# A spherical-harmonic front end, a gated delta layer and a ternary feed-forward layer on eight cores: another written-out order of stages behind the return of unit 0's orders

## The chip, the cores and the metric

The kernel runs on 8 cores of one Trainium2 chip; each core takes 4 of the 32 fields and shares nothing with the others but the memory. The metric is the device time in microseconds of the slowest core. The median before is 577.09 us.

## The reference, cut to what matters

```python
coeff = complex(x[..., 0], x[..., 1]) * sqrt_eig                # 32 fields, l = 256, m = 257
h = irfft(einsum('nlm,mlk->nkm', coeff, pct), n=512, norm='forward')   # 32 x 256 tokens x 512
...
h = h + gated_delta_net(layernorm(h))   # q, k, v: projection, 4-tap causal conv, silu; gate g and beta;
                                        # S = S*exp(g) + k (v - k S)^T beta, read by q; rms norm, silu gate, projection
h = h + ternary_ffn(layernorm(h))       # w = clip(round(w/s), -1, 1)*s by groups of 128;
                                        # silu(x Wg) * (x Wu), then Wd; inner width 1408
```

## The kernel before, in words

**Units.** A core's 4 fields of 256 tokens are cut in blocks of 128 tokens (2) and pairs of fields (2). A unit is one block of one pair, 256 tokens: units 0 and 1 are block 0 of the two pairs, units 2 and 3 block 1.

**The Legendre sum.** It is done in 64 table steps, written `L` in the order, 32 for each block. A step loads one table of 1 MB and runs 32 matmuls on it. SP issues the loads into a ring of three buffers: load s waits until step s-3 has been summed. Every second step ScalarE copies a bank to `z_stage` (L246), and SP stores it to the tensor z in memory in four pieces (L256) from its one queue, between two loads. ScalarE issues the stores of the last two copies of each block itself.

**The return of the orders.** `z.u` is the point at which ScalarE issues the load of unit u's orders out of z (L811), 512 KB. It waits for the stores of its block; for units 2 and 3 it also waits until PE has done `norm` of the unit before. The load of table 32 waits in SP's program for the return of unit 0. `dft0.u` and `dft1.u` are the Fourier sums on PE (L564), which need it.

**The stages of a unit.** `nx` first norm (VectorE, L1076), `xt` its transposes (L574) and their eviction into a high and a low half (ScalarE L851, VectorE), `k0` to `v1` the six channel jobs of 24 matmuls (L529) with their taps on ScalarE and VectorE (L870, L1160), `ba`, `bb` and `decay` the gates, `sk`, `sq`, `sv` silu on ScalarE, `ss` squares (ScalarE, sums on POOL L1316, L1318), `kk`, `qk` (L642), `norm` (L620), `gk`, `gq` (VectorE L1200), `lb` seven level masks on POOL (L1330), `t0`, `ct1` to `tct6` the triangular inverse by levels (L651, L675, L685, L687), `vt` (L660), `r`, `w0`, `w1`, `o`, `oa`, `og`, `ot`, `h0`, `h1` the read-out and its projection, `gate0`, `gate1` its gate, `cr` conv corrections between blocks on POOL, `ln`, `ny`, `yt` the second norm.

**Weights.** `a` is one of 20 pieces of the attention weights: ScalarE makes the high half (L819), VectorE the low one (L1029), and POOL then issues the load four places further on (L1365). `m` is a piece of the ternary weights, on all engines (on PE L767, L769, two pieces late).

**The feed-forward part.** `F` is one of 44 gate and up jobs (PE L735, 16 matmuls; sums on ScalarE L957, VectorE L1256, POOL L1354), and it also finishes the F before it (silu, product, `hid_hi` on ScalarE, `hid_lo` on POOL L1359). `E` finishes the last. `d` is one down step, six matmuls (L749), which needs `hid_lo` of its own F.

**The order.** The text `ORDER` lists every stage of the program once. Each of the five engines walks the same list and issues its own part of each stage, in that order and never ahead of it; waits are by semaphore. PSUM banks are dealt out by a ring in the order of the list. SP's program is apart: it has the loads and stores of the tables in fixed order, and the outputs at the end.

Of the kernel before, what the change touches and what calls it, by code (L numbers as in the profile page):

```python
# [57 lines left out]

ORDER = """
L m L L setup m L m L L L m L L m m m L m L L m m L L L m m m L L L L m L m m L L L L m L L m L a L L m m a m L a a L a L a a a  # L60
z.0 a dft0.0 a dft1.0 nx.0 L m a L xt.0 a L k0.0 ba.0 L k1.0 L a z.1 sk.0 bb.0 q0.0 q1.0 a L decay.0 sq.0 L v0.0 L v1.0 L ss.0 L a
sv.0 kk.0 L a vt.0 norm.0 gk.0 qk.0 L gate1.0 t0.0 gq.0 L ct1.0 L tct1.0 lb.0 a dft0.1 ct2.0 L a tct2.0 a dft1.1 ct3.0 L nx.1 L
cr.0 gate0.0 tct3.0 xt.1 ct4.0 L k0.1 tct4.0 ba.1 L k1.1 ct5.0 bb.1 q0.1 tct5.0 L q1.1 sk.1 sq.1 L L v0.1 ct6.0 L decay.1 tct6.0
cr.1 v1.1 w0.0 w1.0 L a oa.0 o.0 L ss.1 og.0 L qk.1 kk.1 ot.0 norm.1 gq.1 L lb.1 gk.1 m L sv.1 h0.0 L L t0.1 h1.0 ln.0 m L vt.1
ct1.1 L ny.0 gate0.1 tct1.1 yt.0 ct2.1 z.2 m gate1.1 tct2.1 m dft0.2 dft1.2 ct3.1 tct3.1 F nx.2 ct4.1 tct4.1 xt.2 F ct5.1 ba.2
k0.2 k1.2 sk.2 tct5.1 bb.2 q0.2 q1.2 ct6.1 decay.2 tct6.1 v0.2 F v1.2 w0.1 w1.1 m o.1 kk.2 sq.2 oa.1 qk.2 sv.2 og.1 ss.2 m d
norm.2 z.3 gq.2 gk.2 gate0.2 F m lb.2 dft0.3 d ot.1 m vt.2 r.2 h0.1 d t0.2 m h1.1 ct1.2 F tct1.2 ln.1 dft1.3 gate1.2 ct2.2 F
tct2.2 nx.3 F d ct3.2 xt.3 F tct3.2 d m ba.3 k0.3 bb.3 ct4.2 m k1.3 tct4.2 q0.3 q1.3 d decay.3 v0.3 ct5.2 sk.3 d tct5.2 F sq.3
ny.1 ct6.2 v1.3 tct6.2 d m F w0.2 w1.2 m ss.3 sv.3 F o.2 oa.2 kk.3 lb.3 qk.3 norm.3 d gate1.3 gk.3 og.2 gq.3 ot.2 yt.1 gate0.3 F
h0.2 d t0.3 F d F h1.2 ct1.3 F vt.3 tct1.3 d ct2.3 F ln.2 d tct2.3 F d ny.2 ct3.3 d F tct3.3 d F d F ct4.3 d F tct4.3 F yt.2 ct5.3  # L70
d r.3 tct5.3 F d ct6.3 F d tct6.3 d w1.3 w0.3 F o.3 oa.3 og.3 F d d ot.3 F h0.3 F d F h1.3 d ln.3 F ny.3 d F d F d F yt.3 d d F F
d d F d F d F d F F d d F F d F d d F d E d d
"""


# [1380 lines left out]
```

## Time and profile before

| what | value |
|---|---|
| runs | 577.05, 577.09, 581.24 us; median 577.09 |
| the profiled execution | 577.53 us, of which 575.6 us are the span of its slowest core, core 1 |
| spans of the eight cores | 567.1 to 575.6 us |
| PE busy | 477.9 us, 83% of the span |
| VectorE, ScalarE, POOL busy | 332.3, 295.5, 232.5 us |
| bytes moved | 91.80 MB, 74.73 MB on SP's queue |
| chain that ended last | PE 51%, DMA 21%, DVE 11%, ACT 5% |

The spans and the rows below are of core 1 unless another is named. PE is TensorE, DVE is VectorE, ACT is ScalarE, POOL is GpSimd, SP is SyncE; times in rows are us from the start of the span.

### The profile page before, as it was taken

The page shows a single profiled execution, that of the slowest core. Times are in us where ns is not written, and L with a number is a line of the kernel's source. Part 1 is how long each engine was busy: PE and PEld are TensorE (multiplying, and loading weights), DVE is VectorE, ACT ScalarE, POOL GpSimd, SP SyncE. Part 2 cuts the span into 40 slices and gives each one's busy share as a digit, 9 for nine tenths or more (in the row PEclk, how much of TensorE's full clock was granted, in tenths as well). Part 3 has the DMA queues.
Part 4 walks back from the last instruction along what each step waited for, and adds up shares of the span by engine and source line. Part 5 has one row for each costly group of instructions (what it writes and reads, how often), then busy time and mean ns, then how long its engine had stood idle before and what let it go on. Part 6 is the DMA issues. An engine that isn't in the chain of part 4 may idle for free.

```text
span 575.6 us, 12574 instructions; the slowest of 8 cores (567.1 to 575.6 us)
## 1 busy us (share of the span) xinstructions
PE 477.9 (83%) x4830; PEld 358.2 (62%) x4830; DVE 332.3 (58%) x855; ACT 295.5 (51%) x821; POOL 232.5 (40%) x310
## 2 busy tenths in 40 slices
PE   0336566564879699999899999999999999999996
PEld 0225444443468587877578876688776777566672
DVE  0423532225357525565476988889835676578674
ACT  1025443235237533476356766576735666556773
POOL 2122541224220342007442177662354555366664
PEclk9965555556979899999898999999999999999999
DMA  8999999998699989689420011100000100000101
GB/s 226 335 333 342 329 336 334 331 335 277 205 326 328 323 308 318 236 302 310 171 76 1 2 38 56 38 2 0 2 2 1 38 1 1 37 2 1 37 2 38
DMA packets 19900, 91.80 MB, mean 159 GB/s; under 512 B 3776, under 2 KB 6208, under 8 KB 11520
## 3 DMA queue, kind: packets, MB, share of 16 engines
q1 hardware_dynamic: 14640, 74.73, 39.0%
q0 software_dynamic: 4240, 13.90, 7.1%
q10 hardware_dynamic: 960, 2.36, 1.4%
q8 instruction: 39, 0.64, 0.4%
q14 instruction: 21, 0.17, 0.1%
HBM read 86.78 MB, written 4.19 MB: 158 GB/s over the span
## 4 chain that ended last, share of the span: by engine, by line
PE 51%; DMA 21%; DVE 11%; ACT 5%; issue 4%; POOL 4%; SPq 2%; ACTq 0%; DVEq 0%; POOLq 0%
DMA table<-in_table 20%; PE bank L529 12%; PE bank L735 10%; PE bank L238 8%; PE bank L749 6%; PE bank L642 2%; PE bank L574 2%; DVE ch_k L1160 2%; PE bank L564 2%; PE bank L687 1%; DVE acc_u L1256 1%; SPq L256 1%; PE bank L675 1%; POOL acc_u L1354 1%; DVE ch_v L1160 1%
## 5 line engine op out<-in xcount | busy, mean ns | idle before, releaser
L238 PE MATMUL bank<-table,x_scaled 128*32 128x128 f32 x2048 | 95.6, 343 | 57.8 <-DMA table<-in_table 41.6
L238 PEld LDWEIGHTS bank<-table,x_scaled 128*32 128x32 f32 x2048 | 73.4, 136 | 73.8 <-issue 72.0
L1365 POOL DMA_DIRECT2D w_raw<-in_w_all x49 | 27.4, 559 | 149.4 <-DVE w_below L1043 99.6
L1354 POOL TENSOR_TENSOR acc_g<-acc_g 128x256 f32<-128x256 f32 x44 | 37.1, 843 | 64.1 <-DVE acc_g L1256 63.9
L735 PE MATMUL bank<-yt_hi,w_ternary 128*128 128x256 f16 x264 | 60.1, 274 | 0.9 <-DVE ch_v L1160 0.8
L735 PE MATMUL bank<-yt_lo,w_ternary 128*128 128x256 f16 x264 | 60.0, 274 | 0.0
L246 ACT ACTIVATE z_stage<-bank 128x512 f32<-128x512 f32 x32 | 19.1, 596 | 74.8 <-PE bank L238 74.7
L1256 DVE SCALAR_TENSOR_TENSOR acc_g<-bank,w_scale,acc_g 128x256 f32<-128x256 f32 x88 | 38.4, 478 | 32.6 <-ACT acc_g L957 32.6
L529 PE MATMUL bank<-xt_hi,wa_hi 128*128 128x256 f16 x192 | 52.4, 273 | 0.0
L529 PE MATMUL bank<-xt_hi,wa_lo 128*128 128x256 f16 x192 | 52.3, 273 | 0.0
L529 PE MATMUL bank<-xt_lo,wa_hi 128*128 128x256 f16 x192 | 52.3, 273 | 0.0
L1036 DVE TENSOR_SCALAR w_scale<-w_sum 128x4 f32<-128x4 f32 x33 | 9.7, 295 | 70.8 <-ACT w_above L826 70.5
L957 ACT ACTIVATE acc_g<-bank,w_scale 128x256 f32<-128x256 f32 x88 | 36.9, 471 | 23.6 <-PE bank L735 23.1
L1382 POOL TENSOR_TENSOR w_above<-w_above,w_below 128x512 f16<-128x512 f16 x33 | 38.5, 1168 | 17.4 <-DVE w_below L1043 16.7
L826 ACT ACTIVATE w_above<-w_raw 128x128 f16<-128x128 f32 x132 | 38.8, 299 | 11.6 <-DMA w_raw<-in_w_all 11.6
L1256 DVE SCALAR_TENSOR_TENSOR acc_u<-bank,w_scale,acc_u 128x256 f32<-128x256 f32 x88 | 38.3, 476 | 4.8 <-ACT acc_u L957 4.6
L957 ACT ACTIVATE acc_u<-bank,w_scale 128x256 f32<-128x256 f32 x88 | 36.9, 475 | 8.1 <-POOL hid_lo L1359 7.5
L1354 POOL TENSOR_TENSOR acc_u<-acc_u 128x256 f32<-128x256 f32 x44 | 32.8, 746 | 18.0 <-DVE acc_u L1256 17.9
L1359 POOL TENSOR_TENSOR hid_lo<-acc_u,hid_hi 128x256 f16<-128x256 f32 x44 | 30.2, 687 | 0.8 <-ACT hid_hi L968 0.8
L735 PEld LDWEIGHTS bank<-yt_hi,w_ternary 128*128 128x128 f16 x264 | 26.6, 101 | 6.2 <-DVE ch_v L1160 1.1
L1043 DVE SCALAR_TENSOR_TENSOR w_below<-w_raw,w_half 128x512 f16<-128x512 f32 x33 | 29.2, 884 | 0.0
L735 PEld LDWEIGHTS bank<-yt_lo,w_ternary 128*128 128x128 f16 x264 | 26.0, 98 | 5.1 <-issue 0.7
(212 smaller groups left out, 1166.1 us busy)
## 6 DMA issues: line engine op xcount, KB each, us to landing
table<-in_table SPq DMA_DIRECT2D x64, 1024.0 KB, 9.3
w_raw<-in_w_all POOLq DMA_DIRECT2D x53, 256.0 KB, 7.3
x_in<-in_x SPq DMA_DIRECT2D x1, 2056.0 KB, 12.2
out<-h SPq DMA_DIRECT2D x8, 256.0 KB, 2.1
z<-z_stage SPq DMA_DIRECT2D x112, 16.0 KB
z_tok<-z ACTq DMA_DIRECT2D x3, 512.0 KB, 4.7
dft_sb<-in_dft SPq DMA_DIRECT2D x1, 512.0 KB, 22.3
w_tok<-z ACTq DMA_DIRECT2D x1, 512.0 KB, 9.3
```

The lines of the kernel that those rows point to most:

```text
L238: mm = self.nc.tensor.matmul(out, flat[:, j, m * R:m * R + GROUP], table[:, i, j, :], start=(j == 0 and m > 0), stop=(j == J - 1), tile_po ...
L529: mm = nc.tensor.matmul(out_ap, lhs[a](c), rhs[b](c), start=n == 0, stop=n == 3 * chunks - 1)
L735: mm = nc.tensor.matmul(bank(job, r)[:, sl(at * T, T)], wt[:, n, sl(c * P, P)], y[:, c, :], start=not last, stop=last)
L749: mm = nc.tensor.matmul(bank(job, r)[:, :], a[:, (r * FC + f) % FFN_RING, sl(j * P, P)], b, start=(f == 0 and n == 0), stop=(f == FC - 1 a ...
L826: ins = nc.scalar.activation(above[at][:, sl(c * P, P)], raw_of("m", i)[:, sl(c * P, P)], ACT.Abs, accum_out=w_sum[:, at, c:c + 1])
L957: ins = nc.scalar.activation(acc[kind][:, f_at(f, r) % 2, c, :], bank(job, r)[:, sl(c * T, T)], ACT.Copy, scale=group_scale(f, kind, c))
L1043: nc.vector.scalar_tensor_tensor(by_group(below[i % BELOW_RING][:, :]), w, -1.0, half, ALU.mult, ALU.is_gt).then_inc(compared, 1)
L1256: ins = nc.vector.scalar_tensor_tensor(part, bank(job, r)[:, sl(c * T, T)], group_scale(f, kind, 2 + c), part, ALU.mult, ALU.add)
L1354: nc.gpsimd.tensor_tensor(first, first, second, ALU.add).then_inc(sems[f"{kind}_sum"], 1)
L1359: nc.gpsimd.tensor_tensor(t["hid_lo"][:, at, :], acc["u"][:, f_at(f, r) % 2, 0, :], t["hid_hi"][:, at, :], ALU.subtract).then_inc(sems["hi ...
L1365: pool.dma_start(raw_of(kind, i), w_all[A_PIECES + i if kind == "m" else i]).then_inc(raw_loaded[n % RAW_RING], 16)
L1382: nc.gpsimd.tensor_tensor(tern, tern, below[i % BELOW_RING][:, :], ALU.subtract).then_inc(tern_set, 1)
```

## The change

The words of `ORDER` behind the first two stages of unit 0's Fourier sum are put in another order. The set of words is the same, and so are all instructions, shapes, loads and buffers. Up to `z.0 a dft0.0`, behind the 32nd table step, nothing differs. `z.1` moves from behind the fifth table step after `z.0` to behind the eleventh. These are the stretches of the two orders up to unit 1's `dft0`:

```
before:  z.0 a dft0.0 a dft1.0 nx.0 L m a L xt.0 a L k0.0 ba.0 L k1.0 L a z.1 sk.0 bb.0 q0.0 q1.0 a L
         decay.0 sq.0 L v0.0 L v1.0 L ss.0 L a sv.0 kk.0 L a vt.0 norm.0 gk.0 qk.0 L gate1.0 t0.0 gq.0
         L ct1.0 L tct1.0 lb.0 a dft0.1 ct2.0 L ...
after:   z.0 a dft0.0 dft1.0 L L a nx.0 a xt.0 m k0.0 L a ba.0 a L k1.0 a L L bb.0 q0.0 q1.0 L sq.0 v0.0
         L sk.0 decay.0 v1.0 kk.0 ss.0 L a L a sv.0 qk.0 norm.0 gk.0 L z.1 vt.0 gate1.0 gq.0 t0.0 dft0.1
         L ...
```

Table steps are counted from 0: the first `L` behind `z.0` is L32, the last of all L63. The diff:

```diff
-z.0 a dft0.0 a dft1.0 nx.0 L m a L xt.0 a L k0.0 ba.0 L k1.0 L a z.1 sk.0 bb.0 q0.0 q1.0 a L decay.0 sq.0 L v0.0 L v1.0 L ss.0 L a
-sv.0 kk.0 L a vt.0 norm.0 gk.0 qk.0 L gate1.0 t0.0 gq.0 L ct1.0 L tct1.0 lb.0 a dft0.1 ct2.0 L a tct2.0 a dft1.1 ct3.0 L nx.1 L
-cr.0 gate0.0 tct3.0 xt.1 ct4.0 L k0.1 tct4.0 ba.1 L k1.1 ct5.0 bb.1 q0.1 tct5.0 L q1.1 sk.1 sq.1 L L v0.1 ct6.0 L decay.1 tct6.0
-cr.1 v1.1 w0.0 w1.0 L a oa.0 o.0 L ss.1 og.0 L qk.1 kk.1 ot.0 norm.1 gq.1 L lb.1 gk.1 m L sv.1 h0.0 L L t0.1 h1.0 ln.0 m L vt.1
-ct1.1 L ny.0 gate0.1 tct1.1 yt.0 ct2.1 z.2 m gate1.1 tct2.1 m dft0.2 dft1.2 ct3.1 tct3.1 F nx.2 ct4.1 tct4.1 xt.2 F ct5.1 ba.2
-k0.2 k1.2 sk.2 tct5.1 bb.2 q0.2 q1.2 ct6.1 decay.2 tct6.1 v0.2 F v1.2 w0.1 w1.1 m o.1 kk.2 sq.2 oa.1 qk.2 sv.2 og.1 ss.2 m d
-norm.2 z.3 gq.2 gk.2 gate0.2 F m lb.2 dft0.3 d ot.1 m vt.2 r.2 h0.1 d t0.2 m h1.1 ct1.2 F tct1.2 ln.1 dft1.3 gate1.2 ct2.2 F
-tct2.2 nx.3 F d ct3.2 xt.3 F tct3.2 d m ba.3 k0.3 bb.3 ct4.2 m k1.3 tct4.2 q0.3 q1.3 d decay.3 v0.3 ct5.2 sk.3 d tct5.2 F sq.3
-ny.1 ct6.2 v1.3 tct6.2 d m F w0.2 w1.2 m ss.3 sv.3 F o.2 oa.2 kk.3 lb.3 qk.3 norm.3 d gate1.3 gk.3 og.2 gq.3 ot.2 yt.1 gate0.3 F
-h0.2 d t0.3 F d F h1.2 ct1.3 F vt.3 tct1.3 d ct2.3 F ln.2 d tct2.3 F d ny.2 ct3.3 d F tct3.3 d F d F ct4.3 d F tct4.3 F yt.2 ct5.3
-d r.3 tct5.3 F d ct6.3 F d tct6.3 d w1.3 w0.3 F o.3 oa.3 og.3 F d d ot.3 F h0.3 F d F h1.3 d ln.3 F ny.3 d F d F d F yt.3 d d F F
-d d F d F d F d F F d d F F d F d d F d E d d
+z.0 a dft0.0 dft1.0 L L a nx.0 a xt.0 m k0.0 L a ba.0 a L k1.0 a L L bb.0 q0.0 q1.0 L sq.0 v0.0 L sk.0 decay.0 v1.0 kk.0 ss.0 L a
+L a sv.0 qk.0 norm.0 gk.0 L z.1 vt.0 gate1.0 gq.0 t0.0 dft0.1 L lb.0 ct1.0 L tct1.0 a dft1.1 L nx.1 ct2.0 L tct2.0 gate0.0 ct3.0 L
+tct3.0 xt.1 ct4.0 L tct4.0 k0.1 ct5.0 L ba.1 L k1.1 cr.0 a sk.1 q0.1 L L q1.1 tct5.0 L a sq.1 v0.1 ct6.0 L tct6.0 L bb.1 v1.1 w0.0
+w1.0 oa.0 og.0 ss.1 o.0 L L kk.1 sv.1 L a ot.0 decay.1 lb.1 qk.1 norm.1 gq.1 cr.1 gk.1 L L m h0.0 L t0.1 h1.0 m ct1.1 vt.1 L L
+ln.0 ny.0 gate0.1 tct1.1 yt.0 ct2.1 z.2 m gate1.1 m tct2.1 dft0.2 dft1.2 ct3.1 tct3.1 nx.2 F ct4.1 tct4.1 xt.2 F ct5.1 ba.2 k0.2
+k1.2 sk.2 bb.2 tct5.1 q0.2 q1.2 ct6.1 decay.2 tct6.1 v0.2 F v1.2 w0.1 w1.1 m oa.1 o.1 sq.2 ss.2 m z.3 og.1 d kk.2 sv.2 qk.2 norm.2
+gq.2 gate0.2 lb.2 gk.2 ot.1 m F dft0.3 d m r.2 vt.2 h0.1 d t0.2 m h1.1 ct1.2 ln.1 F tct1.2 dft1.3 gate1.2 ct2.2 F nx.3 tct2.2 F d
+ct3.2 xt.3 F tct3.2 ba.3 k0.3 k1.3 bb.3 ct4.2 m d m tct4.2 q0.3 q1.3 decay.3 v0.3 d ct5.2 sk.3 d tct5.2 F ct6.2 v1.3 sq.3 tct6.2 m
+d F w0.2 ny.1 w1.2 ss.3 m o.2 oa.2 sv.3 kk.3 norm.3 lb.3 qk.3 gk.3 og.2 gq.3 F vt.3 ot.2 d yt.1 gate0.3 F h0.2 d t0.3 d ct1.3 F
+tct1.3 h1.2 F gate1.3 d ct2.3 ln.2 F tct2.3 F d F d ct3.3 F tct3.3 d F ny.2 d ct4.3 d F F tct4.3 d F yt.2 ct5.3 d r.3 F tct5.3 d F
+ct6.3 d tct6.3 d F w1.3 w0.3 F oa.3 d o.3 og.3 d F d ot.3 F h0.3 F d F h1.3 ln.3 d F d ny.3 F d F yt.3 d d F d F F d F d F d F d F
+d d F F d d F F E d d d d
```

## Rows read from the trace of the kernel before

**Rows 1.** The page's 40 slices of 14.4 us: tenths busy, PE and DMA.
```profile
PE   0336566564879699999899999999999999999996
...
DMA  8999999998699989689420011100000100000101
```
**Rows 2.** Busy time by stretch: length, PE, PEld, DVE, ACT, POOL, clock, DMA share, GB/s.
```profile
142.00:167.00 25.00, 19.40 (x144) 11.28 (x137) 10.90 (x26) 7.41 (x20) 6.71 (x11) 0.84 0.75 240
167.00:201.00 34.00, 29.01 (x444) 24.43 (x443) 20.14 (x59) 20.68 (x36) 6.32 (x8) 0.95 1.00 326
201.00:230.00 29.00, 27.96 (x388) 22.61 (x387) 12.52 (x36) 10.14 (x21) 10.31 (x19) 0.99 0.95 313
230.00:260.00 30.00, 30.00 (x413) 24.54 (x409) 18.51 (x60) 17.46 (x32) 1.66 (x3) 1.00 0.74 262
```
**Rows 3.** What PE waited for from 140 us on: us in total, times, longest.
```profile
PE bank L238 <- DMA table<-in_table: 12.0, 5, 3.4
PE bank L236 <- issue: 3.1, 1, 3.1
PE bank L749 <- POOL hid_lo L1359: 2.4, 4, 1.7
...
PE bank L574 <- DVE xn L1076: 0.8, 1, 0.8
```
**Rows 4.** Timeline of ACT: the loads of units 1 and 2 are issued.
```profile
177.32 0.35 ACTq L811 DMA_DIRECT2D w_tok<-z  x1
...
290.18 0.35 ACTq L811 DMA_DIRECT2D z_tok<-z  x1
```
**Rows 5.** The same timeline on core 0: the load of unit 2.
```profile
282.76 0.35 ACTq L811 DMA_DIRECT2D z_tok<-z  x1
```
**Rows 6.** Spans of the cores and their mean granted clock: core 0.
```profile
core 0: 567.1 us, clock 0.906
```
**Rows 7.** Timeline of DVE: a low weight half, and nx.0.
```profile
156.67 0.68 DVE L1029 SCALAR_TENSOR_TENSOR wa_lo<-w_raw,wa_hi 128x512 f16<-128x512 f32 x1
...
161.45 1.00 DVE L1076 TENSOR_SCALAR xn<-h,small_pairs 128x512 f32<-128x512 f32 x2 [0.83 <-POOL small_pairs L1304]
```
**Rows 8.** Timeline of PE: L33 and xt.0.
```profile
164.69 1.94 PE L238 MATMUL bank<-table,x_scaled 128*32 128x128 f32 x32 [1.52 <-DMA table<-in_table]
166.55 1.61 PE L574 MATMUL bank<-cst,xn 128*128 128x128 f32 x8
```
**Rows 9.** Timeline of ACT: a high weight half, and the copy of pair 16.
```profile
163.70 0.62 ACT L819 ACTIVATE wa_hi<-w_raw 128x512 f16<-128x512 f32 x1
166.68 0.60 ACT L246 ACTIVATE z_stage<-bank 128x512 f32<-128x512 f32 x1 [2.36 <-PE bank L238]
```
**Rows 10.** Chain that ended last: start, us, piece; eight transposes, a table step, a channel job.
```profile
227.86 0.88 PE bank L574 x8
...
234.29 1.01 PE bank L238 x32
235.30 2.73 PE bank L529 x24
```
**Rows 11.** DMA issues from 140 to 290 us: queue, count, KB, us to landing.
```profile
table<-in_table SPq DMA_DIRECT2D x32, 1024.0 KB, 8.7
...
z_tok<-z ACTq DMA_DIRECT2D x1, 512.0 KB, 6.0
w_tok<-z ACTq DMA_DIRECT2D x1, 512.0 KB, 9.3
```
**Rows 12.** Timeline of SP's queue: the four stores of one pair.
```profile
177.97 1.96 SPq L256 DMA_DIRECT2D z<-z_stage  x4
```
**Rows 13.** Timeline of PE: xt.2.
```profile
304.61 1.97 PE L574 MATMUL bank<-cst,xn 128*128 128x128 f32 x8 [0.76 <-DVE xn L1076]
```
**Rows 14.** Timeline of PE: the first matmul of the last down step but one.
```profile
569.44 0.39 PE L749 MATMUL bank<-wl_hi,hid_hi 128*128 128x512 f16 x1 [1.74 <-POOL hid_lo L1359]
```
**Rows 15.** Busy time by stretch, columns as in rows 2.
```profile
164.00:168.00 4.00, 3.31 (x40) 2.89 (x40) 0.69 (x1) 1.21 (x3) 2.25 (x3) 0.54 0.97 308
```

## The prediction

> **What bounds the kernel now.** I read the slices of the page first. DMA is busy at 8 or 9 tenths in nearly every slice up to the nineteenth, and from there next to nothing moves, while PE is full: the table loads bound the first 285 us, TensorE the rest [rows 1]. The windows split the middle. From 142 to 167 the DMA share is 0.75, because table 32 waits for the return of unit 0's orders; from 167 to 201 it is 1.00 and PE does 29.0 us of 34; from 201 to 260 PE does 58 of 59 us and the DMA share falls to 0.95 and 0.74 [rows 2]. So before 201 us the tables bound, behind it PE's own queue does. The list of waits confirms it: from 140 us on PE waits 12.0 us for tables in five places and 3.1 us for table 32, and all waits outside the table phase together are 6.2 us (2.4 for hid_lo, three of 0.8, of which one is shown, and some smaller) [rows 3].
>
> The end hangs on one point. Unit 2's orders are asked for at 290.18 us on core 1, and its span is 575.6, so 285.4 us follow. Core 0 asks at 282.76 and its span is 567.1: 284.3 us follow [rows 4 to 6]. What happens behind z.2 is nearly the same everywhere, and the slowest core is slow because its table phase is long. I therefore price two parts: up to z.2, and behind it. PE's total work is unchanged (the diff only permutes words), so only idle time and slow clock count, on PE, and on the DMA queues while they bound.
>
> **Part one, up to z.2.** *The stop before xt.0.* Before, nx.0 stood ahead of L32 and its xn was ready at 162.45, hidden under the tables [rows 7]; PE ran xt.0 straight behind L33, at 166.55 [rows 8]. Now a.9 stands behind L33 and nx.0 behind that. ScalarE must first copy pair 16, which waits for L33 (end 166.63), 0.60 us; then a.9, 0.62 [rows 9]; VectorE then takes a.9's low part, 0.68, and nx.0, 1.00 [rows 7]. Sum with small gaps 3.0: xt.0 starts near 169.6, 3.1 us late, and L34 stands behind k0.0 as well (xt.0, the eviction, and one channel job of 2.73 [rows 10]): L34 ends near 176.0, not 169.2. Load 37 is only issued when L34 is done, so it is 6.8 us late; tables 35 and 36 bridge most of that.
> *What pays it back.* PE had two table waits here, 1.72 us at L39 and 3.26 at L41, in the five above (the others: 3.42 at L31, 1.52 at L33, 2.04 at L61). Walking the new order with 1.01 us for a table step and 2.73 for a channel job [rows 10], and one table 7.5 us behind its issue while few are under way, and 8.7 (the median) when three are [rows 11]: L37 near 184.6 (a wait of 2.3), q0 and q1 to 190.0, L38 191, v0, L39 194.7, decay, v1 and kk.0 to 200, L40 and L41 202, qk, and norm near 205.4 (it waits 1.5 for POOL's sums of squares), L42 206.4. SP's stores of the z rows (1.96 us for four issues [rows 12]) hold loads 39 and 41 back; that is in it. At 206.4 the kernel before had the same work done but for the order. Net 0, bounds -2 (the saturated stretch is also rid of unit 1's 512 KB, 1.5 us at 326 GB/s [rows 2]) and +4.5: the 3.1, and 1.4 for k0.0 partly at the low clock.
> *The return of unit 1's orders.* Before, z.1 went out at 177.32 and dft0.1 used it at 214.6: 37 us of cover [rows 4]. Now ScalarE reaches z.1 behind sv.0, near 205 us, and PE wants it after L42, vt.0, gate1.0 and t0.0: 1.0 + 2.7 + 0.4 behind 206.4, at 210.5. This load took 9.3 us among table loads, unit 0's 6.0 with nothing else [rows 11]. So it lands between 211 and 214.3: PE waits 0.5 to 3.8 us; I take 2.5, as tables 43 to 45 are then under way. Behind the waiting dft0.1 stands L43 and behind that load 46: between L43 and L46 PE has only ct1, L44, tct1, dft1.1, L45 and ct2, 5.4 us, against 6.9 to 8.7 for the load, so 1.2 to 3.3 more; I take 1.5. The 2.04 us at L61 may fall away, as it now has ot, decay, qk, norm and h0 ahead of it: -2. Sum of this paragraph +2, bounds -1.5 and +6.
> The Trainium skill, DMA: Bandwidth & Descriptors, section "Queues, rings and completion order", says that each engine takes turns between the queue rows it has work for. By that the half megabyte would not stand behind the tables and dft0.1 would wait some 0.5 us: by it alone the sum would be 2 us less. The 9.3 against 6.0 us says that the sharing costs 3.3 us all the same [rows 11].
>
> **Part two, behind z.2.** *nx.2 ahead of F0.* VectorE no longer does F0's four sums before it, so PE's wait of 0.8 for xn goes [rows 3], and with it the low clock that followed: xt.2 took 1.97 us there [rows 13] against 0.88 for eight such transposes at the full clock [rows 10], and F1 lost another 0.6. Bounds -0.8 and -2.4; I take -1.6. *lb.2 ahead of F3 and piece 28* on POOL takes up to 0.8 at t0.2 [rows 3]: -0.4. *k0.3 and k1.3 together, ny.1 later:* VectorE's tap chain, for which PE waited 0.8, starts about 1.3 us sooner: -0.3. *The tail.* Before, one down step stands between F43 and E0 and two behind; PE waits 1.74 us for hid_lo [rows 14]. Now F43 has nine down steps ahead of it since yt.3, not ten, so it ends one step of 1.47 us sooner, and four follow. The chain of hid_lo, at its own pace of 3.2 us for one F, allows about 1.3: -1.3. *z.3 ahead of norm.2:* ScalarE then stands for PE's norm.2, with sv.2, gate0.2, m28 and F3's evictions behind it; PE has some 9 us of kk.2, qk.2 and d0 meanwhile, and wants sv.2 only at vt.2, so nothing; without that cover up to 3. z.2 stays covered by the same 9 us of PE work. For such new waits I add +0.6, bounds 0 and +3. Sum -3.0, bounds -5.5 and +1.
>
> **The sum.** +0 +2 -3.0 = -1.0 us. The profiled execution took 577.53 us around a span of 575.6, 0.44 above the median of 577.09; 577.53 - 1.0 - 0.44 gives 576.1.
>
> **Rivals.** *Slower: the two returns of idle time on PE compound.* If z.1 takes its 9.3 us and PE's clock falls in the gap before xt.0, k0.0 goes wholly at 1.2 GHz (+2.7) and xt.0 too; core 1 shows the granted clock at 0.54 between 164 and 168 us [rows 15], where PE had waited 3.1 and 1.5 us, and L33 took 1.94 us [rows 3, 8]. Price: 3.1 + 2.7 + 3.8 + 3.3 = 12.9, less 2 at L61, less 2 to 3 of part two: +8, 585. It decides from the point where dft0.1 waits over 4 us or k0.0 runs at the low clock; one core is enough, since the slowest counts. For it: the clock has already fallen on core 1 there. Against: two idle stretches before it were as long and cost only L33 and xt.0.
> The Trainium skill, TensorE: Matmul & The Clock Gate, section "Part 1: The HAM clock gate", makes the low clock the resting state, which activity lifts; the low rows behind the waits agree. By it a longer gap than before speaks for this rival.
> *Faster: the table phase was short of work, not of tables.* kk.0 now runs ahead of L40 and L41 and fills the 3.3 us wait; z.1 no longer loads the full DMA. If the stop before xt.0 is hidden by table 34, which landed near 164 to 168 us anyway, part one is -4, and with part two at -3.5 the time is 569.5.
> *The move itself does nothing:* z.1 comes early or late without PE's noticing, and only the tail is left, -1.3: 575.8, inside the forecast.
>
> **How the numbers follow.** Tell faster from no change only by over 1%, 5.8 us, about what a measurement of this kernel can tell. The forecast, within 1%: 0.57; the slower rival, or part of it beyond 5.8: 0.23; the faster one: 0.20. The range has to take in a part of both, and reaches from the faster rival to near the slower one: 569.5 to 585.
>
> **What would show it.** In the trace after: xt.0 on PE 2 to 4 us behind the end of L33, and L34 near 176; a wait for z in front of dft0.1 of 0.5 to 4 us and one for a table at L46; no wait for xn at xt.2 and none over 0.5 us at the last down step; z.2 at 291 to 293 on core 1 and 282 to 283 us from there to the end. It is wrong if z.2 comes outside 287 to 297, or if the part behind it changes by more than 4 us.

## The result, and the profile after

The changed kernel takes 583.35 us (median of 7 runs, 582.32 to 585.98) against 578.88 us for the kernel before on the same chip (576.66 to 581.24). The ratio is 1.0087, 95% interval 1.0056 to 1.0119: slower by 5.0 us, nine tenths of a per cent. The forecast was 1.0 us faster than 577.09, the median of the first three of those seven runs of the kernel before; its range, 569.5 to 585, takes in the 583.35, but the sign is wrong. The profiled execution took 582.67 us; the slowest core is now core 7, with a span of 580.7, and the spans reach from 570.2 to 580.7. Rows below are of core 7 unless another is named.

The slices of the page, of 14.5 us each, answer to [rows 1]: PE and DMA. In slices twelve to sixteen the DMA digit is now 7 or 8, where it was 9 in four of five, and the twentieth has 7 for 4: the tables come less densely and end later.

```profile
PE   0346465565768969989999999999999999999996
...
DMA  8999999998787787988720002100000000100001
```

The list of what PE waited for from 140 us on (us in total, times, longest) answers to [rows 3]. Tables fell from 12.0 to 7.9 us (in the mean of the eight cores, up to z.2, from 7.4 to 4.3), and other waits took their place: w_tok (unit 1's orders) 4.3, which was not there before, xn 3.9 instead of 0.8, POOL's sums for norm 1.9 instead of 0.2, and, also new, h at a down step.

```profile
PE bank L238 <- DMA table<-in_table: 7.9, 4, 3.1
PE bank L564 <- DMA w_tok<-z: 4.3, 1, 4.3
PE bank L574 <- DVE xn L1076: 3.9, 2, 2.9
PE bank L236 <- issue: 3.0, 1, 3.0
PE bank L749 <- POOL hid_lo L1359: 2.1, 3, 1.7
PE bank L620 <- POOL z_tok L1318: 1.9, 2, 1.5
...
PE bank L749 <- DVE h L1270: 1.0, 1, 1.0
```

The timeline of PE, cut to the lines that the prediction spoke of, answers to [rows 8]. It holds the stop before xt.0 (2.86 us, and xt.0 at the low clock), k0.0's first and last matmul (170.85 to 175.15, 4.3 us against 2.73 in [rows 10]), L34, L37 with its table wait, norm behind POOL, L42, and dft0.1, which waits 4.25 us and then runs at half the clock: 3.58 us for what took 1.94 before.

```profile
168.28 1.97 PE L574 MATMUL bank<-cst,xn 128*128 128x128 f32 x8 [2.86 <-DVE xn L1076]
...
170.85 0.37 PE L529 MATMUL bank<-xt_hi,wa_hi 128*128 128x256 f16 x1 [0.18 <-issue]
...
174.88 0.27 PE L529 MATMUL bank<-xt_hi,wa_lo 128*128 128x256 f16 x1
175.08 1.08 PE L238 MATMUL bank<-table,x_scaled 128*32 128x128 f32 x32
...
183.37 1.08 PE L238 MATMUL bank<-table,x_scaled 128*32 128x128 f32 x32 [1.77 <-DMA table<-in_table]
...
204.97 0.61 PE L620 MATMUL bank<-cst,z_tok 128*128 128x1 f32 x4 [1.51 <-POOL z_tok L1318]
205.44 0.58 PE L620 MATMUL bank<-cst,w_tok 128*128 128x1 f32 x4
205.95 1.08 PE L238 MATMUL bank<-table,x_scaled 128*32 128x128 f32 x32
...
215.12 3.58 PE L564 MATMUL bank<-dft_sb,w_tok 128*128 128x256 f32 x8 [4.25 <-DMA w_tok<-z]
```

The DMA issues from 140 to 300 us (queue, kind, count, KB, median us from issue to landing) answer to [rows 11]. A table landed sooner in the median, 7.3 us instead of 8.7 on core 1 before; unit 1's orders took 13.4 instead of 9.3. The 4.7 of the z_tok line is the median of two: unit 0's orders took 5.3 and unit 2's, with no table beside them, 4.0.

```profile
table<-in_table SPq DMA_DIRECT2D x32, 1024.0 KB, 7.3
...
z_tok<-z ACTq DMA_DIRECT2D x2, 512.0 KB, 4.7
w_tok<-z ACTq DMA_DIRECT2D x1, 512.0 KB, 13.4
```

The timeline of ACT shows when unit 1's and unit 2's orders are asked for, as [rows 4] did.

```profile
201.67 0.35 ACTq L811 DMA_DIRECT2D w_tok<-z  x1
...
296.25 0.35 ACTq L811 DMA_DIRECT2D z_tok<-z  x1
```

The same on all cores, one profiled execution each:

| means of the eight cores | before | after |
|---|---|---|
| z.2 is issued at, mean | 287.54 | 290.49 |
| z.2 on the latest core | 290.81 | 296.25 |
| from z.2 to the end of the span | 284.50 | 284.50 |
| PE idle, from 7 us behind z.0 to z.2 | 13.1 | 14.9 |
| of the idle time, waits for unit 1's orders | 0 | 1.5 |
| PE time lost to the low clock there (length times the missing share of the granted clock) | 3.6 | 5.8 |
| DMA share there | 0.86 | 0.83 |
| unit 1's load, issue to landing | 9.0 | 11.6 |

In these two executions the whole loss of the mean lies between z.0 and z.2: z.2 is 3.0 us later in the mean of the cores and 5.4 on the latest. The part behind z.2 has the same mean; what hides in that is shown with e4 below. The mean understates the metric: the two cores of a pair (0 and 1, 2 and 3, and so on) ask for unit 2's orders 3.6 to 7.4 us apart before and 6.6 to 7.6 after, and the time is that of the latest core.

### The profile page after: what moved, and what is told of

Same layout as the page of the kernel before. It is cut to its first block, busy times and chain, and to the rows that moved or that the text cites. A ratio compares the mean times of both kernels' runs of the same rounds, so it can differ in the third digit from the quotient of the medians.

```text
span 580.7 us, 12574 instructions; the slowest of 8 cores (570.2 to 580.7 us)
## 1 busy us (share of the span) xinstructions
PE 474.8 (82%) x4830; PEld 355.9 (61%) x4830; DVE 337.7 (58%) x855; ACT 294.7 (51%) x821; POOL 233.4 (40%) x310
## 4 chain that ended last, share of the span: by engine, by line
PE 51%; DMA 23%; DVE 11%; ACT 5%; issue 5%; POOL 3%; SPq 1%; ACTq 0%; DVEq 0%
DMA table<-in_table 19%; PE bank L529 12%; PE bank L735 10%; PE bank L238 8%; PE bank L749 6%; DMA w_tok<-z 2%; PE bank L642 2%; PE bank L574 2%; PE bank L564 2%; PE bank L675 1%; PE bank L687 1%; DVE acc_u L1256 1%; ACT w_above L826 1%; PE bank L685 1%; DVE ch_k L1160 1%
## 5 line engine op out<-in xcount | busy, mean ns | idle before, releaser
L238 PE MATMUL bank<-table,x_scaled 128*32 128x128 f32 x2048 | 93.7, 338 | 52.9 <-DMA table<-in_table 36.9
## 6 DMA issues: line engine op xcount, KB each, us to landing
x_in<-in_x SPq DMA_DIRECT2D x1, 2056.0 KB, 12.2
w_tok<-z ACTq DMA_DIRECT2D x1, 512.0 KB, 13.4
```

The lines of the kernel that those rows point to most:

```text
L238: mm = self.nc.tensor.matmul(out, flat[:, j, m * R:m * R + GROUP], table[:, i, j, :], start=(j == 0 and m > 0), stop=(j == J - 1), tile_po ...
```

## The experiments

All ratios are to the kernel before on the same chip, with 95% intervals. Waits and landing times are of the one profiled execution of each kernel. "The stretch" is the order from z.0 to ba.0.

**Which half holds the loss.** Two kernels join the orders at the last table step, where both have done the same stages: e4 has the changed order up to there and the old one behind, e5 the reverse.

```diff
 e4, against the changed kernel, behind L63
-ny.0 gate0.1 tct1.1 yt.0 ct2.1 z.2 m gate1.1 m tct2.1 dft0.2 dft1.2 ct3.1 tct3.1 nx.2 F
+ny.0 gate0.1 tct1.1 yt.0 ct2.1 z.2 m gate1.1 tct2.1 m dft0.2 dft1.2 ct3.1 tct3.1 F nx.2
...
 e5, against the kernel before, behind L63
-ny.0 gate0.1 tct1.1 yt.0 ct2.1 z.2 m gate1.1 tct2.1 m dft0.2 dft1.2 ct3.1 tct3.1 F nx.2
+ny.0 gate0.1 tct1.1 yt.0 ct2.1 z.2 m gate1.1 m tct2.1 dft0.2 dft1.2 ct3.1 tct3.1 nx.2 F
...
```

> The changed order up to and with ln.0 behind L63, then the order of the kernel before from ny.0 on. Theory one: the loss lies ahead of z.2 (z.2 went out 2.95 us later in the mean of the cores, 5.4 us later on the latest), and the part behind it is worth nothing either way, as it took 284.5 us in the mean in both: ratio to before 1.006 to 1.012, as for the whole change (1.0087). Rival: the new order behind z.2 costs what its own good parts give, so that without its costs or gains the ratio moves by over 0.003 from 1.0087, to under 1.0055 or over 1.012.

> The order of the kernel before up to L63, then the changed order from ny.0 on. Theory one (loss ahead of z.2, tail paced by the chain of hid_lo at 3.2 us for one F whatever stands between): ratio to before 0.998 to 1.002, and from the issue of z.2 to the end 284 to 285 us. Rival, my forecast's part two: 3 us less behind z.2, ratio 0.995. A second rival: up to 1 us more, ratio 1.002 to 1.004.

Measured: e4 1.0124 (1.0097 to 1.0151), z.2 at 292.66 in the mean and 284.96 from there; e5 0.9997 (0.9974 to 1.0020), z.2 at 287.17 and 284.51. The head carries the loss: with it the kernel is slower, without it it is not. That e5 is inside its first theory says that the 3.0 us that I had for the part behind z.2 are not there.

e4 is outside its first theory, just past the mark of its rival (over 1.012): with the old order behind z.2 the changed head reads 0.4% worse than with the new one, about as much as the two intervals allow by chance. The traces say that a part of it is real. Behind z.2 four of the profiled kernels have the old order (the kernel before, e4, e6, e7) and ten the new one. In the old order PE waits 0.76 us for xn in front of xt.2 on every core. On 13 of the 32 cores the granted clock then falls (0.94 instead of 1.00 over the 30 us behind z.2), and the part behind z.2 takes 285.4 to 286.4 us, 285.85 in the mean; on the other 19 it takes 284.33 in the mean. In the new order the wait is gone, the clock falls on none of the 80 cores, and all lie between 284.4 and 285.0, mean 284.49. The new order thus saves 1.4 us where the clock had fallen and costs 0.2 where it had not, 0.5 us saved in the mean of all. In the profiled execution of the kernel before it had fallen on core 1 alone, so that the means of the table above came out alike. Its xt.2 is in [rows 13]; here is core 7's, at the full clock behind the same wait.

```profile
305.30 1.09 PE L574 MATMUL bank<-cst,xn 128*128 128x128 f32 x8 [0.76 <-DVE xn L1076]
```

**The stop before xt.0.** Three kernels. e1 puts nx.0 alone back ahead of the two table steps; e9 puts back the whole stretch; e7 makes the stop in the kernel before and changes nothing else.

```diff
 e1, against the changed kernel
-z.0 a dft0.0 dft1.0 L L a nx.0 a xt.0 m k0.0 L
+z.0 a dft0.0 dft1.0 nx.0 L L a a xt.0 m k0.0 L
 e9, against the changed kernel
-z.0 a dft0.0 dft1.0 L L a nx.0 a xt.0 m k0.0 L a ba.0 a L
+z.0 a dft0.0 a dft1.0 nx.0 L m a L xt.0 a L k0.0 ba.0 a L
 e7, against the kernel before
-z.0 a dft0.0 a dft1.0 nx.0 L m a L xt.0 a L k0.0
+z.0 a dft0.0 dft1.0 L m L a nx.0 a xt.0 a L k0.0
```

> The changed order, with nx.0 put back ahead of L32 (directly behind dft1.0). The 2.9 us wait of PE for xn in front of xt.0 goes. Theory of PE's idle time: load 37 goes out 3 us sooner, z.2 is 2.5 to 3 us earlier and the ratio to before is 1.003 to 1.005. Rival, the tables bound this stretch: PE then waits for table 37 and later ones instead, z.2 moves by under 1 us, ratio 1.007 to 1.010.

> The changed order, with the stretch from z.0 to ba.0 as before: nx.0 ahead of L32, a.9 ahead of dft1.0, L34 ahead of k0.0, so that load 37 goes out some 6 us sooner and DMA stays full. Theory two (the late L34 starves the ring, and moving nx.0 alone only moved the wait to k0.0 and L37): no wait for xn or the low halves, z.2 2 to 3 us earlier in the mean than with the whole change, ratio to before 1.002 to 1.006. Rival (the tables catch up by L41 anyway, as my walk had it): ratio 1.008 or more.

> The kernel before with one part of the change: a.9, nx.0 and a.10 stand behind L33, the rest as it was, L34 still ahead of k0.0. PE waits about 2.9 us for xn at xt.0. If PE's idle time adds up: ratio 1.004 to 1.006. If the 5 us of table waits at L39 and L41 take it in, as my walk had it: ratio 0.998 to 1.002, the table waits down by 2 to 3 us.

Measured: e1 1.0107 (1.0075 to 1.0140), e9 1.0103 (1.0072 to 1.0134), e7 1.0009 (0.9994 to 1.0025). That PE's idle time adds up came true in none of them; e9 and e7 came out where the tables take the wait in, and e1 just above that. In e7 PE waits 3.0 us for xn on top, and its idle time in front of table steps shrinks by as much: idle time of PE from z.0 to z.2 is 12.8 us, against 13.1 without the stop. In e1 the wait for xn is gone and two others have come, here on its core 5: k0.0 waits for VectorE, which now makes two weight halves behind the norm, and L37 waits longer for its table.

```profile
165.61 1.94 PE L238 MATMUL bank<-table,x_scaled 128*32 128x128 f32 x32 [1.92 <-DMA table<-in_table]
170.75 0.27 PE L529 MATMUL bank<-xt_hi,wa_hi 128*128 128x256 f16 x1 [0.88 <-DVE wa_lo L1029]
182.53 1.08 PE L238 MATMUL bank<-table,x_scaled 128*32 128x128 f32 x32 [2.56 <-DMA table<-in_table]
```

So the stop, though it is the plainest new wait in the trace, costs 0.09% by itself in the timed runs, with an interval that takes in zero: the next table is late by then, and PE would have stood for that. The trace of e7 alone would have said otherwise. From z.0 to z.2 it takes 142.6 us in the mean of the cores against 140.5 in the kernel before, and 6.2 us against 3.6 go to the low clock. So a difference of 2 us between single profiled executions is no measure of the order here.

**Where unit 1's load is issued.** e2 moves z.1 back behind the fifth table step in the changed order. e6 moves it behind the eleventh in the order before, where dft0.1 comes three table steps later than in the changed one, so that the load stays covered.

```diff
 e2, against the changed kernel
-k1.0 a L L bb.0 q0.0 ... norm.0 gk.0 L z.1 vt.0
+k1.0 a L z.1 L bb.0 q0.0 ... norm.0 gk.0 L vt.0
 e6, against the kernel before
-k1.0 L a z.1 sk.0 bb.0 ... sv.0 kk.0 L a vt.0
+k1.0 L a sk.0 bb.0 ... sv.0 kk.0 L z.1 a vt.0
```

> The changed order, with z.1 put back to behind the fifth table step after z.0. PE no longer waits for it in front of dft0.1 (0.5 to 4.3 us on six cores, none on two), nor runs dft0.1 at the low clock on the core that waited longest. Theory one: 1.5 us in the mean and 4 to 6 us on the latest core, so the ratio to before is 1.000 to 1.004. Rival, the 512 KB in the stretch where DMA is full delay the tables by the 1.5 us that PE saves: ratio 1.007 to 1.010.

> The kernel before with z.1 alone moved to behind the eleventh table step, L42; dft0.1 stays where it was, behind tct1.0, so some 7 us or more of PE work cover the load. If taking 512 KB out of the stretch of full DMA pays (the faster rival): 1.5 us, ratio 0.996 to 0.998. If the load then lands late in some cores (up to 13.4 us were seen): ratio 1.001 to 1.004. Otherwise no change, 0.998 to 1.002.

Measured: e6 1.0042 (1.0021 to 1.0063). That is the edge of what was expected if the load lands late, but nobody waits for it in e6: it costs 0.4% all the same. It takes 10.9 to 13.1 us to land (mean 12.2), where it took 9.0. First it pays: counted from z.0, in the mean of the cores, ScalarE's copies behind L41 and L43 start 2.7 and 2.8 us earlier than before, as the full stretch is rid of 512 KB. Then, with the load among tables 43 to 45, the copies behind L45 and L47 start 1.2 and 3.5 us later. The table steps of core 5 from the timeline of PE show it, L42 to L48 (the last line is two steps); first the kernel before.

```profile
200.62 1.26 PE L238 MATMUL bank<-table,x_scaled 128*32 128x128 f32 x32
205.51 1.08 PE L238 MATMUL bank<-table,x_scaled 128*32 128x128 f32 x32
209.44 1.08 PE L238 MATMUL bank<-table,x_scaled 128*32 128x128 f32 x32
211.04 1.08 PE L238 MATMUL bank<-table,x_scaled 128*32 128x128 f32 x32
...
215.26 1.08 PE L238 MATMUL bank<-table,x_scaled 128*32 128x128 f32 x32
219.48 2.19 PE L238 MATMUL bank<-table,x_scaled 128*32 128x128 f32 x64
```

The same steps of core 5 in e6, with dft0.1 between them. From the start of L43 to the start of L47 it takes 22.4 us, not 14.0. L44 stands for 1.6 us with no releaser in the trace, L45 for 2.8 on its table, and the Fourier sum behind them, whose load was issued at 198.4 and had landed 12.0 us later, runs at the low clock: 3.72 us instead of 1.94.

```profile
200.46 1.08 PE L238 MATMUL bank<-table,x_scaled 128*32 128x128 f32 x32 [0.16 <-issue]
205.17 1.08 PE L238 MATMUL bank<-table,x_scaled 128*32 128x128 f32 x32
210.78 1.08 PE L238 MATMUL bank<-table,x_scaled 128*32 128x128 f32 x32 [1.61 <-issue]
215.23 1.94 PE L238 MATMUL bank<-table,x_scaled 128*32 128x128 f32 x32 [2.79 <-DMA table<-in_table]
218.87 3.72 PE L564 MATMUL bank<-dft_sb,w_tok 128*128 128x256 f32 x8
223.27 1.21 PE L238 MATMUL bank<-table,x_scaled 128*32 128x128 f32 x32
227.61 1.95 PE L238 MATMUL bank<-table,x_scaled 128*32 128x128 f32 x64
```

Not all of this is the load's doing. e7 ran on the same chip, has the load at its old place, where it landed in 4.8 to 6.6 us, and was 0.09% slower, not 0.42%. Its core 5 has L44 and L45 late as well, and the same slow dft0.1 behind them:

```profile
212.66 1.08 PE L238 MATMUL bank<-table,x_scaled 128*32 128x128 f32 x32 [0.47 <-issue]
216.16 1.78 PE L238 MATMUL bank<-table,x_scaled 128*32 128x128 f32 x32 [1.83 <-DMA table<-in_table]
219.64 3.71 PE L564 MATMUL bank<-dft_sb,w_tok 128*128 128x256 f32 x8
```

In the mean of the cores L43 to L47 takes 14.1 us in the kernel before, 17.1 in e7 and 20.4 in e6. Against e7, e6 gains 2.6 us from L33 to L43 and gives back 3.3 from there to L47, and at z.2 the two are level to 0.1 us (142.6 behind z.0). That the move costs 0.4% rests on the timed runs; the traces show the gain and the loss behind it, and not a net cost of that size.

In the changed kernel these two steps are not late: its load too is behind the eleventh step, and no core waits at L44 or L45, and at most 0.8 us at L46. There dft0.1 stands ahead of L43, and what shows is its own wait, 1.5 us in the mean of the cores. e2 takes it away on every core (the load lands in 8.5 us in the mean), PE's idle time falls to 13.7 and the low clock's share to 4.9 us, and yet the ratio is 1.0083 (1.0057 to 1.0110), as its rival had it. From z.0 to z.2 the profiled execution is 2.0 us shorter than the changed kernel's in the mean of the cores; the timed runs don't confirm it, though their interval for the difference, about 0.4% to either side, would allow it.

**The three together, and in pairs.** Beside the stretch and z.1 there is norm.0, which waits 1.5 us for POOL. I crossed the three edits, so that each is there with and without the others: norm.0 and gk.0 behind vt.0, z.1 behind the fifth step, the stretch as before.

```diff
 e10 (all three), against the changed kernel
-z.0 a dft0.0 dft1.0 L L a nx.0 a xt.0 m k0.0 L a ba.0 a L k1.0 a L L bb.0 ... qk.0 norm.0 gk.0 L z.1 vt.0
+z.0 a dft0.0 a dft1.0 nx.0 L m a L xt.0 a L k0.0 ba.0 a L k1.0 a L z.1 L bb.0 ... qk.0 L vt.0 norm.0 gk.0
 e8: only norm.0 and gk.0; e11: the stretch and z.1; e12: the stretch and norm.0; e13: z.1 and norm.0
```

> As the one before it, and z.1 behind the fifth table step and norm.0 and gk.0 behind vt.0. The three waits of the changed order (2.9 for xn, 1.5 for z.1, 1.5 for POOL's sums ahead of norm.0) are all gone. Theory: they and the low clock behind them are the whole loss, ratio to before 0.997 to 1.002. Rival: the spacing of the table steps further on (L51 L52, L56 L57, L59 L60 in pairs) costs as well, ratio 1.004 or more.

> The changed order, with norm.0 and gk.0 behind vt.0 alone. So far: the whole change 1.0087, z.1 early 1.0083, the stretch of before 1.0103, all three with norm late 1.001. If the 1.5 us wait for POOL's sums of squares ahead of norm.0 is the part that counts: ratio 1.001 to 1.005. If it only makes room for a longer wait at dft0.1 (the load of unit 1 lands 10 to 13 us behind its issue, and dft0.1 then comes sooner than it): 1.007 to 1.011, with the wait for z.1 up by about 1.5 us.

> The stretch of before and z.1 early, norm.0 as changed. If the late load of unit 1 is what takes back the gain of the stretch (it leaves one step at a time for tables 44 to 47): ratio 1.001 to 1.005, table waits at L43 to L46 shorter than with the stretch alone. If norm.0 is what counts: 1.007 to 1.011.

> The stretch of before and norm.0 late, z.1 as changed. If the late load of unit 1 is the main loss: ratio 1.006 to 1.010. If norm.0 is: 1.001 to 1.004.

> z.1 early and norm.0 late, the stretch as changed, with the 2.9 us wait for xn. If the stretch costs nothing of its own, as it did in the kernel before (1.0009): ratio 0.999 to 1.003. If it costs: 1.004 to 1.007.

| stretch | norm.0 | z.1 behind step 11 | z.1 behind step 5 | what z.1 early gives |
|---|---|---|---|---|
| changed | ahead of L42 | 1.0087 (1.0056 to 1.0119) | e2 1.0083 (1.0057 to 1.0110) | 0.0004 |
| as before | ahead of L42 | e9 1.0103 (1.0072 to 1.0134) | e11 1.0049 (1.0028 to 1.0070) | 0.0054 |
| changed | behind vt.0 | e8 1.0131 (1.0103 to 1.0159) | e13 1.0066 (1.0043 to 1.0089) | 0.0065 |
| as before | behind vt.0 | e12 1.0110 (1.0076 to 1.0143) | e10 1.0010 (0.9989 to 1.0030) | 0.0100 |

With all three mended the changed order is as fast as the one before within 0.3%, whatever else it differs in. Of the expectations, e10's theory and e11's first one came true, and e13's second; e8 and e12 came out 0.2% and 0.1% above the range of the ones that gave the loss to the late load. The place of z.1 is the main factor: 1.0108 in the mean of the left column and 1.0052 of the right, 0.56% or 3.2 us, with an interval of about 0.2% to either side. The old stretch costs 0.16% or gives 0.21% while z.1 is late, and gives 0.34% and 0.56% once it is early. norm.0 moved gives 0.17% and 0.39% with z.1 early, and costs 0.44% (e8) and 0.07% with z.1 late. A single difference between two of these kernels has an interval of about 0.4% to either side, so most of the single ones are not clear of noise; the mean over four pairs is safer. What the late load does is seen at dft0.1. In the four kernels of the left column PE waits for it 1.5, 1.5, 2.9 and 3.2 us there in the mean of the cores (in the order of the rows) and dft0.1 takes 0.3, 0.3, 1.2 and 1.5 us longer, 3.1 us together in the mean of the four; in the right column there is no such wait and no slow dft0.1. From z.0 to the start of L43 the left kernels take 2.6 us more in the mean, and from there to z.2 as long as the right ones to 0.3 us. So in this order the price of the late load is PE's wait for it and the low clock behind it. e8 is the largest loss of all. Its trace says how: the 1.5 us that norm.0 waited are handed on to dft0.1, which can't start before the load has landed: its wait for z.1 grows from 1.5 us in the mean of the cores to 2.9, and on five cores of eight it then runs at the low clock, on core 2 so:

```profile
216.78 3.78 PE L564 MATMUL bank<-dft_sb,w_tok 128*128 128x256 f32 x8 [3.66 <-DMA w_tok<-z]
```

Time gained ahead of dft0.1 can be lost in this wait while z.1 is late, and the table fits that: the old stretch and norm.0 moved bring 0.45% and 0.28% in the mean with z.1 early, and 0.02% and a loss of 0.26% with it late. None of the versions beats the kernel before.

## Why the prediction was wrong

**What held.** The walk of the table steps. On core 7, the slowest, L37 ended at 184.45 (184.6 in the walk), L38 at 190.81 (191), L39 at 194.55 (194.7), L40 and L41 at 201.48 (202), norm began at 204.97 (205.4) after the forecast 1.5 us, and L42 ended at 207.03 (206.4). xt.0 stood 2.86 us behind the end of L33 (2 to 4), and L34 ended at 176.16 (176.0). That it fits to 0.6 us is in part luck: the walk was made from core 1's rows, and on core 1 L42 ended at 203.5; the eight cores lie between 201.2 and 209.1. That the stop is paid back by the table waits is what e7 shows. The wait of 2.04 us at L61 went too; one of 1.82 came at L55.

**The steps that failed.** The sum had +2 for the part up to z.2 and −3.0 for the part behind it. From the slowest core before (core 1) to the slowest after (core 7) z.2 came 6.1 us later and the part behind it was 1.0 us shorter, 285.43 to 284.45. Either miss alone turns the sign; the larger is the first.

**The return of unit 1's orders, +2 forecast.** Its terms were a wait of 2.5 us at dft0.1, 1.5 for a late table 46, less 2 at L61. The load was taken to land in 6.0 to 9.3 us, the two ends being what such loads took where they had been before. The 6.0 was called a load with nothing else; 0.6 MB of weight pieces moved beside it, and no table. At its new place the load took 9.8 to 13.4 us. ScalarE also reached it sooner than I had it, at 201.67 and not near 205, which hid part of that: the wait was 4.25 us on core 7, 1.7 to 2.0 on four cores, 0.5 on one and none on two. On core 7 alone it came with 1.6 us more of low clock. Table 46 wasn't late there. With L61 gone and L55 new, this makes +5.7 where +2 was forecast, nearly all of the miss up to z.2; the crossed runs give the late load 3.2 us in the mean of four pairs.

What moved beside it fits the long landing. The queues' packets, megabytes and share of the 16 DMA engines on core 7 after, from the load's issue to its landing: 2.63 MB of tables (queue q1) and 0.47 MB of weight pieces (q0) went beside its own half megabyte (q10).

```profile
q1 hardware_dynamic: 434, 2.63, 67.7%
q10 hardware_dynamic: 144, 0.52, 17.6%
q0 software_dynamic: 137, 0.47, 9.3%
```

And on core 1 before, at the old place.

```profile
q1 hardware_dynamic: 421, 2.43, 80.3%
q10 hardware_dynamic: 144, 0.52, 15.6%
q0 software_dynamic: 32, 0.08, 3.7%
```

In the mean of the cores it was 3.0 MB beside the load and 11.6 us after, 2.4 MB and 9.0 us before, and 1.1 MB and 5.7 us in e7, with the DMA engines busy 0.94 to 1.00 of the time in all three. By the rule from the Trainium skill (DMA: Bandwidth & Descriptors, section "Queues, rings and completion order") that each engine takes turns between the queue rows, dft0.1 would have waited 0.5 us; the 13.4 us to landing, against 4.0 for unit 2's with no table beside it, say that taking turns didn't shield this load from the tables and weight pieces around it. What I had counted as a relief, 512 KB out of the full stretch (up to 1.5 us), shows in e6, 2.6 us up to L43 against e7, and is gone again by L47.

**Part two, −3.0 forecast.** Measured: −1.0 on the slowest core, 0 in the mean of the two profiled executions, −0.5 in the mean of all with either order, and in the timed runs 0.9997 (e5). *nx.2, −1.6:* the wait of 0.8 went, on the mark, and the fall of the clock behind it with it. But the term was read off core 1, the one core of eight where the clock had fallen; over all executions it is 13 cores of 32, and there the whole part is 1.4 us shorter in the new order, near what the term had. *lb.2:* PE waits 1.13 us at t0.2 where it waited 0.78; the sign was wrong. *The taps:* 0.99 against 0.83, wrong too. *The tail, −1.3:* nothing. The hid_lo instructions on POOL near the end, core 7, are one F apart, and stay 3.21 us apart in both kernels. First the kernel before:

```profile
564.82 0.67 POOL L1359 TENSOR_TENSOR hid_lo<-acc_u,hid_hi 128x256 f16<-128x256 f32 x1
568.03 0.67 POOL L1359 TENSOR_TENSOR hid_lo<-acc_u,hid_hi 128x256 f16<-128x256 f32 x1
```

And the changed one:

```profile
570.59 0.67 POOL L1359 TENSOR_TENSOR hid_lo<-acc_u,hid_hi 128x256 f16<-128x256 f32 x1
573.80 0.67 POOL L1359 TENSOR_TENSOR hid_lo<-acc_u,hid_hi 128x256 f16<-128x256 f32 x1
```

The chain of hid_lo paces this stretch, from the start of F33 to the end 43.40 us before and 43.39 after. Taking a down step from among the F's gives PE slack that it can't use; the prediction had named the chain's pace and credited 1.3 us all the same. The old wait of 1.74 us [rows 14] is still there to the hundredth, and a new one stands further up: the first matmul of a down step finds its bank still held for a result add that VectorE does behind F35 and F36.

```profile
548.06 0.38 PE L749 MATMUL bank<-wd_hi,hid_hi 128*128 128x512 f16 x1 [1.00 <-DVE h L1270]
...
574.52 0.39 PE L749 MATMUL bank<-wl_hi,hid_hi 128*128 128x512 f16 x1 [1.74 <-POOL hid_lo L1359]
```

**The rivals.** The slower one named a place, a price and a point: dft0.1 waiting over 4 us or k0.0 at the low clock, on one core. Both happened on core 7, the slowest, and it asks for unit 2's orders 5.4 us later than any core did before. The rival's account of it was half right. Two idle stretches on PE compounding is what the trace of one core looks like, and its longer wait for unit 1's orders is what came; but its first stretch, the stop before xt.0, cost nothing clear of noise (e7, e1), and taking either away alone (e1, e9, e2) brought nothing measurable. The faster rival had kk.0 fill the table wait, which it did in part (7.4 us of table waits became 4.3 in the mean of the cores), without any gain. That the move itself does nothing is refuted by e6 and by the crossed runs.

**What stays open.** That traffic on the same DMA engines makes the load slow is supported by the bytes beside it and by e7, but no run has it at its new place with the other traffic removed, so it is argued and not isolated. Undone one at a time, the edits bring 0.04% (z.1) and lose 0.16% (the stretch) and 0.44% (norm.0); undone together they bring 0.77%. For the stretch and norm.0 the wait at dft0.1 that takes their gain in is a reason; for z.1 alone (e2) there is none, beyond the width of its interval. Open too is what is slow in e6 beyond what e7 also shows, and which core of a pair gets ahead.

## What to carry to other kernels

Price a load that is moved by what will be under way around its new place: a landing time taken from a row with less beside it is too short, and whatever is gained ahead of its reader can be lost in the wait for it. Don't judge one change by one trace: compare the trace with that of another kernel on the same chip whose timed runs show no loss. A new wait on an engine that was about to wait for something else anyway can be free, however plainly it stands in the profile, so subtract it from the next wait before adding it to the sum. Where a chain across engines has a fixed interval, count its intervals from first to last in the new order before crediting the engine that waits for it.

## What the runs showed of the hardware

- A load of 512 KB took 3.7 to 5.0 us with no table beside it (units 2 and 3, changed kernel), 9.0 in the mean at its place before, and 9.6 to 14.1 behind the eleventh step (e9): the same bytes by a factor of three.
- Waits of like length left the clock up on one core and down on another: dft0.1 took 1.99 us behind 2.64 us of waiting in e9 (core 1) and 3.00 behind 2.17 in e12 (core 5). In e6 and e7 it took 3.7 on core 5 with no wait of its own, behind two late table steps. And the same wait of 0.76 us in front of xt.2 was followed by a fall of the clock on 13 cores of 32; with the wait gone it fell on none of 80.
- The two cores of a pair are 3.6 to 7.6 us apart at z.2 in the kernels before and after, and 1.6 to 11.4 over all fourteen profiled executions, with the same program on both. A single core's times before and after can differ by more than the change does: core 5 took 570.5 us before and 576.9 after, core 1 575.6 and 571.5.
